# Attention scores of six units as three products of parts, kept in the place of the experts' split weights

## What was changed

In the units 2 to 7 the rotated keys and the queries are kept as a high part (rounded to fp32r) and a low part (the rest). The scores become three products: high by high, high by low, low by high. The parts lie in the tile that later holds the experts' split weights, so these are split in units 8, 9, 10 and 11, and the second expert weight is loaded in two halves. The sums of the rotation go back to PSUM, ScalarE copies their high part, VectorE subtracts for the low part; likewise for the queries. The copy of the queries moves ahead of the last exponential. Some steps of the third routing are done one turn earlier.

```diff
@@ -132,7 +132,9 @@
 MORE = (("x", QT, 2 * QT), ("c", KT, 2 * KT), ("x", 2 * QT, TT), ("c", 2 * KT, 3 * KT), ("c", 3 * KT, B * KT))
 TURN_UNIT = (1, 1, 2, 4, 6)
-W_HI_UNIT = (6, 7, 9, 10)
+W_HI_UNIT = (8, 9, 10, 11)
+
+PARTS = range(2, 8)
 ROUTE_UNIT = (11, 12, 13, 14)
 SPLIT_UNIT = (2, 5, 8)
 CLEAR_UNIT = 12
...
@@ -245,6 +247,9 @@
         sel_exp = flat(c_parts[:, 1, :, :])
         b2_hi = x_parts[:, 0, 0, 0:D]
         b2_lo = x_parts[:, 0, 1, 0:D]
+        k_hi, k_lo = (w_ffn[:, at:at + 4 * NK].rearrange("p (n f k) -> p n f k", f=2, k=NK) for at in (W2_HI, W2_LO))
+        q_hi, q_lo = (w_ffn[:, at + HW:at + HW + 4 * NQ].rearrange("p (n f q) -> p n f q", f=2, q=NQ)
+                      for at in (W1_HI, W1_LO))
         act_out = e_buf[:, 0, 0:BUF * CH].rearrange("p (n t) -> p n t", t=CH)
         mid = e_buf[:, 0, BUF * CH:2 * BUF * CH].rearrange("p (n t) -> p n t", t=CH)
...
@@ -409,9 +417,10 @@
             assert len(rest) == REST
             sp.dma_start(w_ffn_raw[:], w1_t).then_inc(in_up, 16)
             spread_reciprocals(0)
-            sp.wait_ge(w12_lo_done, 2)
-            sp.dma_start(w_ffn_raw[:], w2_t).then_inc(in_down, 16)
             spread_reciprocals(1)
+            for i in range(2):
+                sp.wait_ge(w12_lo_done, i + 1)
+                sp.dma_start(w_ffn_raw[:, i * HW:(i + 1) * HW], w2_t[:, i * HW:(i + 1) * HW]).then_inc(in_down[i], 16)
             sp.wait_ge(split_done, 2 * B)
             sp.wait_ge(c_hi_done, B)
...
@@ -512,22 +521,30 @@
                     pe.wait_ge(q_done, n + 1)
                 elif n == 0:
                     pe.wait_ge(rope_done, 1)
+                if n in PARTS:
+                    pe.wait_ge(q_lo_done, n - PARTS[0] + 1)
                 after(pe, exp_done, 4 * n + 2 * r)
                 for kt in range(2 * r, 2 * r + 2):
                     if n == 0 and r == 0:
                         pe.wait_ge(rope0_part, kt + 1)
-                    for half in range(2):
+                    if n in PARTS:
+                        factors = ((k_hi, q_hi), (k_hi, q_lo), (k_lo, q_hi))
+                    else:
+                        factors = ((k_rot, q_sb),)
+                    terms = [(kp, qp, half) for half in range(2) for kp, qp in factors]
+                    for i, (kp, qp, half) in enumerate(terms):
                         for h in range(GH):
                             rows = slice(32 * h, 32 * h + 32)
                             ins = mm(bank(h)[:, (kt % 2) * NQ:(kt % 2 + 1) * NQ],
-                                     k_rot[rows, n % 2, half, kt * P:(kt + 1) * P], q_sb[rows, n % 2, half, :],
-                                     start=(half == 0), stop=(half == 1))
+                                     kp[rows, n % 2, half, kt * P:(kt + 1) * P], qp[rows, n % 2, half, :],
+                                     start=(i == 0), stop=(i == len(terms) - 1))
                 ins.then_inc(scores_done, 1)
             def weigh(n):
                 pe.wait_ge(v_done, 2 * n + 2)
                 pe.wait_ge(q_done, min(n + 3, UNITS))
+                after(pe, q_lo_done, min(max(n + 3 - PARTS[0], 0), len(PARTS)))
                 if n == ROUTE_UNIT[3]:
                     pe.wait_ge(logits_taken, 1)
                 if n == UNITS - 1:
...
@@ -830,7 +849,14 @@
             def queries_out(n, at=QUERY_B):
                 act.wait_ge(q_filled, n + 1)
                 after(act, scores_done, 2 * n - 2)
-                copy(flat(q_sb[:, n % 2, :, :]), bank(at)).then_inc(q_done, 1)
+                to = q_hi if n in PARTS else q_sb
+                copy(flat(to[:, n % 2, :, :]), bank(at)).then_inc(q_done, 1)
+
+            def keys_hi(n):
+                after(act, scores_done, 2 * n - 2)
+                for half in range(2):
+                    act.wait_ge(k_summed, 2 * (n - PARTS[0]) + half + 1)
+                    copy(k_hi[:, n % 2, half, :], ps[KEY_P][:, half, :]).then_inc(k_hi_done, 1)
             def values_out(n, half, at=VALUE_B):
                 w = GH * DH
...
@@ -882,7 +908,9 @@
                         copy(comb_rows, bank(ROWS_B)[0:E, :]).then_inc(rows_done, 1)
             def w12_hi(i):
-                act.wait_ge(in_up if i < 2 else in_down, 16)
+                act.wait_ge(in_up if i < 2 else in_down[i - 2], 16)
+                if i:
+                    act.wait_ge(scores_done, 2 * PARTS[-1] + 2)
                 at = (W1_HI, W1_HI + HW, W2_HI, W2_HI + HW)[i]
                 copy(w_ffn[:, at:at + HW], w_ffn_raw[:, (i % 2) * HW:(i % 2 + 1) * HW]).then_inc(w12_hi_done, 1)
...
@@ -890,6 +918,8 @@
                 b, s = divmod(n, G)
                 exps(n, 0, 0)
                 exps(n, 0, 1)
+                if n + 1 in PARTS:
+                    keys_hi(n + 1)
                 if n == CLEAR_UNIT:
                     combT_clear()
                 if n == 1:
...
@@ -925,9 +955,11 @@
                 if n + 1 < UNITS:
                     values_out(n + 1, 0)
                     values_out(n + 1, 1)
+                if n + 2 in PARTS:
+                    queries_out(n + 2)
                 if not late:
                     exps(n, 1, 1)
-                if n + 2 < UNITS:
+                if n + 2 < UNITS and n + 2 not in PARTS:
                     queries_out(n + 2)
                 for i in range(len(MORE)):
                     if n == TURN_UNIT[i] and TURN_B[i] != PV_B:
...
@@ -1079,9 +1111,27 @@
                 after(dve, scores_done, 2 * n - 2)
                 dve.wait_ge(k_sin, n)
                 dve.wait_ge(k_cos, n)
+                if n in PARTS:
+                    at = ps[KEY_P]
+                    v.tensor_tensor(at[:, 0, :], at[:, 0, :], rope_s[:, 1, :], ALU.subtract).then_inc(k_summed, 1)
+                    v.tensor_tensor(at[:, 1, :], at[:, 1, :], rope_s[:, 0, :], ALU.add).then_inc(k_summed, 1)
+                    return
                 at, cos = k_rot[:, n % 2, :, :], ps[KEY_P]
                 v.tensor_tensor(at[:, 0, :], cos[:, 0, :], rope_s[:, 1, :], ALU.subtract).then_inc(k_turned, 1)
                 v.tensor_tensor(at[:, 1, :], cos[:, 1, :], rope_s[:, 0, :], ALU.add).then_inc(rope_done, 1)
+
+            def keys_lo(n):
+                for half in range(2):
+                    dve.wait_ge(k_hi_done, 2 * (n - PARTS[0]) + half + 1)
+                    ins = v.tensor_tensor(k_lo[:, n % 2, half, :], ps[KEY_P][:, half, :],
+                                          k_hi[:, n % 2, half, :].bitcast(F32), ALU.subtract)
+                ins.then_inc(rope_done, 1)
+
+            def queries_lo(n):
+                dve.wait_ge(q_done, n + 1)
+                after(dve, scores_done, 2 * n - 2)
+                v.tensor_tensor(flat(q_lo[:, n % 2, :, :]), bank(QUERY_B), flat(q_hi[:, n % 2, :, :]).bitcast(F32),
+                                ALU.subtract).then_inc(q_lo_done, 1)
             def clip(n, r, i):
                 dve.wait_ge(exp_done, 4 * n + 2 * r + i + 1)
...
@@ -1224,7 +1274,7 @@
                 if more:
                     rotate_sin(n + 1)
                     rotate_cos(n + 1)
-                if s == 2 and b:
+                if s == 2 and b and n + 1 not in PARTS:
                     scale(b - 1, 0)
                     scale(b - 1, 1)
                 if more:
...
@@ -1232,6 +1282,11 @@
                 if n == 0:
                     norm_stats([c_rows[:, t, :] for t in range(KT, 2 * KT)], c_slot(KT)).then_inc(var_done, 1)
                 clip(n, 0, 0)
+                if n + 1 in PARTS:
+                    keys_lo(n + 1)
+                    if s == 2 and b:
+                        scale(b - 1, 0)
+                        scale(b - 1, 1)
                 clip(n, 0, 1)
                 if n == 3:
                     shifts(4, c_slot(2 * KT), 2 * KT)
...
@@ -1250,6 +1305,8 @@
                     route(0, "logits")
                 if n == 0:
                     shifts(3, x_slot(QT), TT - QT + KT)
+                if n + 2 in PARTS:
+                    queries_lo(n + 2)
                 clip(n, 1, 1)
                 if s == 2 and b:
                     scale(b - 1, 3)
...
@@ -1332,7 +1389,7 @@
             for n in range(CHUNKS * FT):
                 if n == SPREAD_AT[0]:
                     scale_last(0)
-                if n == ROUTE_AT[0] + 1:
+                if n == ROUTE_AT[0]:
                     route(2, "turned")
                 weigh_mid(n)
                 if n == 0:
...
```

More of the change, by code:

```diff
@@ L285, in build @@
         in_up = sem("in_up")
-        in_down = sem("in_down")
+        in_down = [sem(f"in_down{i}") for i in range(2)]
         in_exp = sem("in_exp")
@@ L312, in build @@
         rope0_part = sem("rope0_part")
+        k_summed = sem("k_summed")
+        k_hi_done = sem("k_hi_done")
+        q_lo_done = sem("q_lo_done")
         q_filled = sem("q_filled")
@@ L784, in _ @@
                         spread(i)
+                if n == ROUTE_AT[1]:
+                    route(2, 1)
                 if n >= LAG:
@@ L794, in _ @@
                     project(B - 1)
```

(10 more changed lines are left out.)

## What the kernel has to compute

```python
def layer(x, ctx):                       # x (4, 256, 128), ctx (4, 512, 128)
    q = (norm(norm(x)) @ Wq)             # 16 heads of 64
    k, v = split(norm(ctx) @ Wkv)        # 16 heads of 64
    k = concat([k1 * cos - k2 * sin, k2 * cos + k1 * sin])
    attn = clip(q @ k.T * 64 ** -0.5, -11, 11)
    x = x + (softmax(attn) @ v) @ Wo + bo
    h = norm(x)                          # then 8 experts, the 2 best of each token
    return x + sum(combine[t, e] * (gelu(h @ w1[e].T + b1[e]) @ w2[e].T + b2[e]))
```

## Baseline

| | before |
|---|---|
| time, median of 3 runs | 282.82 us (282.65 to 282.9) |
| the profiled execution: its time, its span | 282.65 us, 280.9 us |
| TensorE busy (matmuls) | 269.8 us, 96% of the span |
| VectorE busy | 216.5 us, 77% |
| ScalarE busy | 164.1 us, 58% |
| GpSimd busy | 201.8 us, 72% |
| all matmuls of scores, busy | 64.4 us, 1024 passes |
| granted TensorE clock | full throughout |

### Profiler output for the unedited kernel

One profiled execution on the slowest core, in us unless ns is written; L12 is line 12 of the kernel. 1 busy time (PEld: TensorE's weight loads), 2 busy tenths in 40 slices (PEclk: granted clock), 3 DMA queues, 4 the chain that ended last, 5 costly groups with the idle time before them and its releaser, 6 DMA issues.

```text
span 280.9 us, 6312 instructions
## 1 busy us (share of the span) xinstructions
PE 269.8 (96%) x2503; PEld 207.0 (74%) x2503; DVE 216.5 (77%) x364; ACT 164.1 (58%) x248; POOL 201.8 (72%) x153
## 2 busy tenths in 40 slices
PE   7897899999999999999999999999999999979994
PEld 7786677677767769676867876776887688758882
DVE  5999775869668698748499983899969998974543
ACT  2765966555656954455556326555555465758782
POOL 2356989879698787667579875448695767869891
PEclk9999999999999999999999999999999999999999
DMA  6990000000070000403600000150000800000101
GB/s 207 325 329 2 0 4 0 2 0 2 2 153 2 0 2 0 152 2 84 147 2 0 2 0 2 50 104 2 0 2 16 287 3 0 4 0 0 39 2 37
DMA packets 12061, 13.83 MB, mean 49 GB/s; under 512 B 1208, under 2 KB 9848, under 8 KB 11776
## 3 DMA queue, kind: packets, MB, share of 16 engines
q1 hardware_dynamic: 11760, 13.30, 16.5%
q10 hardware_dynamic: 272, 0.13, 0.2%
HBM read 12.84 MB, written 0.59 MB: 48 GB/s over the span
## 4 chain that ended last, share of the span: by engine, by line
PE 65%; POOL 12%; DVE 9%; issue 5%; DMA 3%; ACT 3%; SPq 2%; POOLq 1%; DVEq 0%; ACTq 0%
PE ps L541 18%; PE ps L522 18%; POOL w_split L1476 10%; PE ps L441 7%; PE ps L442 6%; PE ps L443 6%; PE ps L586 4%; DMA x_all<-x 3%; PE ps L562 3%; PE ps L447 2%; DVE cT_all L1039 1%; POOL rstd L1382 1%; ACT e_buf L849 1%; DVE rope_s L1070 1%; DVE e_buf L1315 1%
## 5 line engine op out<-in xcount | busy, mean ns | idle before, releaser
L1392 POOL TENSOR_TENSOR half_sum<-e_buf 128x512 f32<-128x512 f32 x64 | 92.7, 1470 | 40.2 <-DVE e_buf L1089 40.0
L849 ACT ACTIVATE e_buf<-ps 128x1024 f32<-128x1024 f32 x64 | 63.5, 1025 | 55.2 <-PE ps L522 55.2
L1089 DVE TENSOR_SCALAR e_buf<-e_buf 128x1024 f32<-128x1024 f32 x64 | 62.0, 990 | 33.6 <-ACT e_buf L849 33.6
L522 PE MATMUL ps<-q_sb,k_rot 32*128 32x256 f32 x1024 | 64.4, 387 | 0.8 <-ACT q_sb L833 0.8
L522 PEld LDWEIGHTS ps<-q_sb,k_rot 32*128 32x128 f32 x1024 | 49.3, 184 | 14.5 <-issue 10.6
L541 PE MATMUL ps<-e_buf,v_sb 128*64 128x256 f32 x512 | 58.8, 382 | 0.2 <-issue 0.2
L541 PEld LDWEIGHTS ps<-e_buf,v_sb 128*64 128x64 f32 x512 | 35.8, 137 | 21.3 <-issue 5.6
L1476 POOL TENSOR_TENSOR w_split<-e_buf,w_split 128x512 fp32r<-128x512 f32 x31 | 39.8, 1292 | 13.3 <-ACT w_split L987 12.8
L1400 POOL TENSOR_TENSOR key_sum<-half_sum 128x512 f32<-128x512 f32 x30 | 42.3, 1431 | 3.2 <-PE ps L562 2.2
L987 ACT CAST w_split<-e_buf 128x512 fp32r<-128x512 f32 x32 | 19.7, 615 | 11.7 <-DVE e_buf L1315 11.1
L839 ACT COPY v_sb<-ps 128x512 f32<-128x512 f32 x32 | 18.6, 588 | 11.0 <-PE ps L443 9.4
(11 more groups left out here) (148 smaller groups left out, 493.6 us busy)
## 6 DMA issues: line engine op xcount, KB each, us to landing
o_scaled<-recips SPq DMA_DIRECT2D x6, 512.0 KB, 6.2
w_ffn_raw<-w_t SPq DMA_DIRECT2D x2, 1024.0 KB, 6.2
w_ffn_raw<-shares SPq DMA_DIRECT2D x4, 256.0 KB, 4.1
e_buf<-shares SPq DMA_DIRECT2D x4, 256.0 KB, 5.8
cT_all<-ctx_in SPq DMA_DIRECT2D x1, 768.0 KB, 8.7
e_buf<-wk SPq DMA_DIRECT2D x1, 512.0 KB, 4.1
e_buf<-wq SPq DMA_DIRECT2D x1, 512.0 KB, 5.0
e_buf<-wv SPq DMA_DIRECT2D x1, 512.0 KB, 6.6
```

The costliest lines, as they stand in the source:

```text
L522: ins = mm(bank(h)[:, (kt % 2) * NQ:(kt % 2 + 1) * NQ], k_rot[rows, n % 2, half, kt * P:(kt + 1) * P], q_sb[rows, n % 2, half, :], start=( ...
L849: nc.scalar.activation(e_at(n, r)[:, 2 * i:2 * i + 2, :, :].rearrange("p h k q -> p (h k q)"), flat(ps[i][:, :, :]), ACT.Exp, scale=SCALE) ...
L1089: v.tensor_scalar(e, e, E_MIN, E_MAX, ALU.max, ALU.min).then_inc(clip_done, 1)
L1392: ins = nc.gpsimd.tensor_tensor(half_sum[:, r, heads, :], e[:, heads, 0, :], e[:, heads, 1, :], ALU.add)
```

## Timing with the edit

Slower: a run takes 1.2% more time than it did.

The changed kernel takes 286.02 us (median of 5 runs, 285.76 to 286.30) against 282.82 us before: 1.0117 times as long, 95% interval 1.0106 to 1.0128, so 3.2 us slower. The profiled execution took 286.02 us, its span is 284.1 us.

The account below looks back on a forecast made before the run. TensorE was taken to bound the kernel where the change acts. 6 us gained on scores, less 1.5 for the queries' copy and 1 for late keys and splits, made 3.5 us less: 279.3 us, between 276.5 and 283.5.

Parts of the forecast that it names:

- TensorE bounds the stretch: From 80 to 100 us TensorE was taken as the bound, busy 19.97 of 20 us, VectorE 14.09, ScalarE 13.68.
- A round falls from 1.93 to 1.44 us, 6 us in all: Twelve score rounds, units 2 to 7: 12 steps of 0.12 us replace 8 of 0.24, freeing 0.5 us a round.
- 0.25 us a unit for the queries' copy ahead of the last exponential: Each unit's last exponential waits for the queries' copy, so next scores and clip start later: 1.5 us charged in all.
- The keys' chain ends just as TensorE comes to the next values: Keys' products, sums, copy and subtraction end about 6 us after the clip, where over 3 us were to spare.
- The unit with the output's scaling: The keys' chain will be late in this unit; together with the expert splits in units 8 to 11, 1 us.
- ScalarE's two more copies: ScalarE gets two more copies of keys a unit; named among what comes, with no time of their own charged.
- Later splits of the experts' weights: Expert splits pressed into units 8 to 11; charged together with the late output-scaling unit as another 1 us.
- The strongest way to the other side: Keys' parts late in every unit by about 1.4 us: 8.4 lost against 6 gained, 285.2 us; chance of slower 0.22.

## Afterwards

### Why the prediction was wrong

The prediction was 3.5 us faster; the kernel became 3.2 us slower. The main cause: in three slots (slot n is the stretch in which TensorE does the scores of unit n) the parts of the keys came on top of other work of VectorE or ScalarE, and TensorE, which had been busy nearly without a break, stood, and behind one of these waits ran a stretch at half clock. In slot 3 it waited 1.99 us for the low part of the keys and then had the clock halved for about 3.4 us; in slot 1 it waited 2.61 us instead of 0.81 us for a copy of ScalarE. With these two put right by moving 2.6 us of VectorE's statistics and 1.65 us of ScalarE's normalisation, and all parts kept, the kernel took 281.02 us (282.49 for the kernel before on that chip) instead of 286.02 (282.82).

- **TensorE bounds the stretch.** Right before the change: in slots 3 to 6 it is busy 48.6 of 48.7 us. After it, TensorE still bounds slots 2, 4, 5 and 7.
- **A round falls from 1.93 to 1.44 us, 6 us in all.** Right in kind, too large. A round of parts takes 1.70 us from its first start to its last end against 2.01 us, so 0.31 us less: 3.7 us in all. From the first start of a round to that of the next line it is 1.63 us for 12 steps, 0.136 us a step, where float32 had 1.94 us for 8. The prediction took 0.12 us from products that use the whole array, one at a time; four row groups side by side are 0.016 us a step slower than that.
- **0.25 us a unit for the queries' copy ahead of the last exponential.** With parts in three units only, whose slots are free of other work, two of the three slots where such a copy is moved grew by 0.13 and 0.15 us and the third by nothing. Right in kind; by these three about 0.6 us for six units rather than 1.5.
- **The keys' chain ends just as TensorE comes to the next values; late only in the unit with the output's scaling, 1 us with the later splits.** This is the step that failed. In the plain slots the chain is indeed in time: in slot 5 it ends at 86.1 us and TensorE comes to the values at 86.6. But over 3 us to spare before the change holds for such slots (3.6 in slot 5) and not for slot 3, where it was 1.2: that slot starts with 2.6 us of VectorE's statistics ahead of the rotation. They had been hidden while the chain was a copy and a subtraction shorter. The chain was priced on an empty VectorE queue, which was not read slot by slot. Slot 3 grew by 2.7 us while its scores shrank by 0.6 us; with the statistics moved ahead it took 11.83 us instead of 15.17.
- **The unit with the output's scaling.** It did lose, and 0.8 us is near the 1 us charged, but not by a late chain: in slot 6 the low parts are done at 97.70 us, just as TensorE ends its scores. It then waits 1.43 us, for ScalarE's copy of the output that its transposes need; that copy had itself waited for ScalarE's queue and for the scaling. So the size was near by luck.
- **ScalarE's two more copies were named and charged nothing.** ScalarE is busy only 60%, but in the timeline it does its work in the program's order: its 0.68 us of waiting and 1.13 us of copying in slot 1 moved the copy that frees a bank for TensorE's transposes from 33.45 to 35.35 us. That is 1.8 of the 1.9 us by which slot 1 grew; with 1.65 us of normalisation taken out of its way, slot 1 was 1.3 us shorter. In slot 6 the same queue and the scaling took 1.4 us (0.8 us longer, though the scores save 0.6 us).
- **The clock was not in the sum.** It was at full level throughout in the profile before; all five executions after have a mean of 0.991 to 0.994. Behind the wait of 1.99 us the profiled one ran at half clock. That costs about 1.3 us: slot 3 took 15.17 us with it and 13.91 without it, behind the same wait, in the kernel in which only ScalarE's normalisation in slot 1 was moved; in the kernel in which only VectorE's statistics were moved, the six executions with a mean clock of 0.993 or 0.994 took 1.2 us more than the two at 1.0.
- **Later splits of the experts' weights.** Charged as part of the 1 us; free: slots 8 to 11 take 51.4 us before and after. With no unit in parts and the rest of the change in place the kernel took 282.18 us against 282.40, no difference that can be told.
- **The strongest way to the other side gave 285.2 us**, near the measured time but for another reason: it had the parts late in every unit by 1.4 us. They are late in one slot. With parts in units 3, 5 and 6 alone the kernel was faster, 280.82 us.

The sum as measured, from the slots' lengths: -3.7 for the scores, +1.9 in slot 1, +3.3 in slot 3 (2.0 of waiting, 1.3 of clock), +1.4 in slot 6, +0.7 in the other slots, -0.4 behind slot 8: +3.2 us. Slot 6 can be taken apart further. With parts in units 3, 5 and 6 the chain is out of it, and it takes 11.31 us, the full gain of its scores. With parts in units 2, 4 and 7 chain and scaling are in it, its own scores are float32, and it takes 12.02 us. In the changed kernel it takes 12.70: VectorE's clip just before it takes 1.36 us instead of 0.69, beside GpSimd's sums. Why this clip is longer stays open.

### What to carry to other kernels

When work is added to a chain between engines, lay it over each iteration's own queue, not over the mean one: an engine that is busy 60 or 77% can be full just where the chain passes, and an in-order engine that waits for the new link delays everything behind it. Choose the iterations that take the new form by what else their slot holds, or move one-off work first; here that turned 3.2 us of loss into 1.5 us of gain. Where the bounding engine has run without gaps, a new gap can also cost its clock (here about 1.3 us behind a wait of 2.0), so price a wait above what it lasts.

### What the runs showed of the hardware

Four row groups of 32 rows with fp32r operands over 256 columns step every 0.136 us (48 passes in 1.63 us), against 0.12 us for one product on the whole array and 0.24 us for the float32 passes. That is four products in 1.13 times the time of one on the whole array, 3.5 times the rate. From the timeline of the kernel after, a round and the line behind it:

```profile
52.24 1.70 PE L538 MATMUL ps<-w_ffn 32*128 32x256 f32 x48 [0.19 <-ACT e_buf L875]
...
53.87 3.67 PE L558 MATMUL ps<-e_buf,v_sb 128*64 128x256 f32 x32
```

(The Trainium skill, "TensorE: Matmul & The Clock Gate", Part 3, Measured speedup vs the span model, has 3.07 times for four row tiles over 512 columns. The trace agrees that they run side by side, and its 3.5 is somewhat more, for these shapes and against a product on the whole array.)

The clock halved behind single waits of 2.0 and 2.6 us of an engine otherwise busy, once at most in a profile and then for about 3.4 us, and not behind each such wait. In the profile of the changed kernel it stayed full behind 2.61 us in slot 1 and fell behind 1.99 us in slot 3; with ScalarE's normalisation in slot 1 moved alone it stayed full behind 2.01 us in slot 3. Executions of one kernel differ too: of eight with VectorE's statistics moved alone, two had a mean clock of 1.0 (no trace shows their waits). Behind shorter waits (1.4 us in slot 6, 1.8 us for the last reciprocals, which every kernel here has) no profile shows it. What decides stays open.
